# A graph attention layer and a mixture of experts on one core: first-layer bias moved into a row of W1, second layer one block later, ranks summed on TensorE, and another order ahead of the first blocks

## The chip, the cores and the metric

One core of a Trainium2 chip runs the whole program, launched once. The metric is device time in microseconds (us), the median of several runs. Next to the times stands one profiled execution, whose trace the rows below are from.

## What is computed

The reference, cut to its core (6250 nodes of 256 values, 100000 edges, 4 heads of 64, 8 experts, top 2):

```python
def gnn(x, edge_attr, W_src, W_dst, att_src, att_dst, bias, ln_gamma, ln_beta, prelu_w, edge_index):
    h_src = (x @ W_src).reshape(n, HEADS, OUT_DIM); h_dst = (x @ W_dst).reshape(n, HEADS, OUT_DIM)
    a_src = einsum('nhc,hc->nh', h_src, att_src); a_dst = einsum('nhc,hc->nh', h_dst, att_dst)
    e = leaky_relu(a_src[src] + a_dst[dst]); p = exp(e - segment_max(e, dst)[dst])
    alpha = p / segment_sum(p, dst)[dst]
    out = segment_sum(alpha[:, :, None] * h_src[src], dst) + bias
    return prelu(layernorm(out) * ln_gamma + ln_beta)
def ffn(x, Wg, bg, bias, W1, b1, W2, b2):
    w, idx = top_k(x @ Wg + bg + bias, 2); w = softmax(w)
    h = relu(x @ W1[e] + b1[e]); y = h @ W2[e] + b2[e]
    return sum of w * y over the two experts of each row
x = x + gnn(layernorm(x), ...)
x = x + ffn(layernorm(x), ...)
```

## The kernel before

The program runs in three stages, each its own set of loops on all engines, with semaphores between them.

**First stage.** The 49 tiles of 128 rows are loaded, normalised, transposed and multiplied with the two weight matrices (each fp32 operand as a high and a low float32r part, three matmuls per product). The result goes to a table in HBM.

**Edge stage.** 98 supersteps of 1024 edges. Per superstep GpSimd gathers 8 x 128 rows of the table with indirect DMAs (L615) into one of six buffers of `msg`; VectorE makes selection matrices, scores and weighted messages; ScalarE takes the exponentials; TensorE sums the messages by node block into PSUM, and VectorE adds them into `acc`. Beside it, once in a turn of six supersteps, ScalarE loads a piece of W2 and of W1 and copies its high part, VectorE subtracts it for the low part (L745, L748), and SyncE stores W2's parts to HBM. W1's parts stay in SBUF (`w1h`, `w1l`).

**Last stage.** A table of numbered steps sets the order of every engine: each engine runs `for n in range(STEPS)` and takes what falls into step n. Seven groups of seven tiles are prepared; group g starts at `START[g]`, and its stages stand at fixed offsets. Stage 0 to 1 scale the sums and add the bias (L1234, L1245), 2 to 4 layer-norm statistics and root, 5 to 7 the normalisation (`first_norm`, L1270 and L1275, on VectorE), 8 and 9 the PReLU, 10 and 11 load x and add it (`add_x`, L1063, on GpSimd), 13 to 15 the second statistics and root, 16 and 17 the second normalisation on ScalarE (L1145). 17 to 20 transpose and gate (L1514, L1526), 21 and 22 choose two experts (`both` marks them, L1313). Then GpSimd's `count_taken` sums the marks of the tiles before (L1075), TensorE's `ranks` turns them into ranks (L1533), `places` makes row numbers `slot_i` (L1336), and GpSimd scatters the rows by expert to `x_sorted` (L1086). Rows of `x_sorted` that nobody writes are filled with zeros first (L1038).

Groups form four chunks (1, 2, 3 and 1 groups), sorted apart. From step BLK0 on, each step also handles one of 126 blocks of 128 sorted rows. For block b TensorE runs `first_layer` (bias matmul L1555 from six-row bf16 weights, then six float32r matmuls of 512 columns, L1559 to L1561) for b + 1, transposes x for b + 2 (L1544), and `second_layer` (bias L1578, twelve matmuls of 256 columns, L1583 to L1585) for b, and transposes the hidden values of b + 1 (L1571). ScalarE casts the high halves (`xTh`, `hh`) and takes the ReLU into `hpre`; VectorE subtracts the low halves (`xTl` L1399, `hl` L1405), the latter behind `prepare(n)`. SyncE loads `xb` and stores `yb`. The merges gather each row's two results, weigh and add them. All queues are in program order, so an instruction that waits holds what stands behind it on its engine.

## Time and profile before

| | |
|---|---|
| median of 3 runs | 2009.09 us (2008.68 to 2009.16) |
| the profiled execution | 2007.86 us, span of its instructions 2005.9 us |
| mean granted TensorE clock | 0.846 of 2.4 GHz |
| busy: TensorE, VectorE, GpSimd, ScalarE | 72%, 57%, 50%, 18% |

Busy shares are averages over three stages with different limits. A busy TensorE isn't one at its peak: its matmuls overlap, so that starts, not lengths, tell the pace. In a timeline the bracket gives the idle time before an instruction and what ended it.

### The profile page before, as it was taken

The numbers are of one execution on the slowest core, as the hardware profiler recorded it, in microseconds if no ns is written. First come the engines' busy times: TensorE is split into PE (matmuls) and PEld (weight loads), VectorE is DVE, ScalarE is ACT, GpSimd is POOL, SyncE is SP. The second block draws the span as 40 slices with busy tenths as digits, with TensorE's granted clock in tenths as the row PEclk, the third lists the DMA queues.
The fourth block names the chain that finished last, engine by engine and source line by source line (L and its number), as shares of the span: only waits on it lengthen the run. The fifth ranks groups of instructions, "written<-read, shape, count | busy, mean of one in ns | idle before, by whom it ended". The sixth has DMA issues, their size and how long they took to land. (4 is left out here: it accounts for less than half of the span.)

```text
span 2005.9 us, 31508 instructions
## 1 busy us (share of the span) xinstructions
PE 1440.2 (72%) x7680; PEld 1122.9 (56%) x7681; DVE 1138.2 (57%) x2565; ACT 367.5 (18%) x1069; POOL 997.3 (50%) x1066
## 2 busy tenths in 40 slices
PE   0926676577777687788888502677788898999994
PEld 0714455455555565666666401465666676777773
DVE  6665555565665676666676448577453633433343
ACT  0710000000000000000000001233233243344341
POOL 0047777777777777777777202113344303300252
PEclk9967777887878888988988855788788899999997
DMA  5245555555555555555555482223343333422474
GB/s 164 93 116 154 148 146 148 153 149 153 142 146 152 156 150 152 144 144 153 152 149 152 129 310 91 89 86 118 124 132 103 102 113 105 132 90 80 124 210 126
DMA packets 184702, 274.87 MB, mean 137 GB/s; under 512 B 41235, under 2 KB 133652, under 8 KB 184027
## 3 DMA queue, kind: packets, MB, share of 16 engines
q0 software_dynamic: 47040, 130.12, 23.7%
q1 hardware_dynamic: 128178, 133.41, 20.7%
q10 hardware_dynamic: 9324, 9.69, 1.7%
q14 instruction: 119, 0.97, 0.2%
q8 instruction: 41, 0.67, 0.1%
HBM read 202.71 MB, written 70.40 MB: 136 GB/s over the span
## 5 line engine op out<-in xcount | busy, mean ns | idle before, releaser
L615 POOL DMA_INDIRECT msg<-h_src_table,idx x784 | 754.5, 962 | 247.6 <-issue 247.6
L824 PE MATMUL ps_agg<-msg,sel_e 128*128 128x260 f32 x2336 | 650.9, 444 | 73.9 <-DVE sel_e L726 73.8
L824 PEld LDWEIGHTS ps_agg<-msg,sel_e 128*128 128x128 f32 x2336 | 514.8, 224 | 188.7 <-DVE sel_e L726 92.1
L702 DVE TENSOR_TENSOR msg<-msg,ps_w 128x2048 f32<-128x2048 f32 x98 | 223.3, 2278 | 0.3 <-ACT ps_w L625 0.3
L726 DVE SCALAR_TENSOR_TENSOR sel_e<-ps_col,block_base,dst_f 128x1024 f32<-128x1024 f32 x146 | 187.1, 1282 | 42.4 <-issue 42.4
L625 ACT ACTIVATE ps_w<-score 128x32 f32<-128x32 f32 x98 | 19.7, 201 | 950.9 <-DVE score L696 950.9
L1104 POOL DMA_INDIRECT S<-y_sorted,slot_i x84 | 80.8, 962 | 218.6 <-DMA y_sorted<-yb 147.4
L1583 PE MATMUL ps_y<-w2h,hh 128*128 x504 | 162.6, 323 | 28.6 <-DVE hl L1405 28.6
L801 PE MATMUL ps_tab<-node_parts,sel_n 128*128 x1168 | 51.6, 176 | 181.7 <-DVE sel_n L669 175.0
L1405 DVE TENSOR_TENSOR hl<-ps_t,hh 128x256 fp32r<-128x256 f32 x252 | 95.2, 418 | 135.0 <-ACT hh L1182 134.8
L669 DVE TENSOR_SCALAR sel_n<-row_b,node_id 128x1024 bf16<-128x1024 int16 x146 | 71.5, 512 | 174.4 <-issue 168.2
L1399 DVE TENSOR_TENSOR xTl<-ps_x,xTh 128x256 fp32r<-128x256 f32 x126 | 53.4, 424 | 203.3 <-ACT xTh L1169 203.2
L801 PEld LDWEIGHTS ps_tab<-node_parts,sel_n 128*128 128x128 bf16 x1168 | 38.9, 98 | 199.1 <-issue 196.6
L1584 PE MATMUL ps_y<-w2l,hh 128*128 x504 | 149.7, 297 | 0.0
L1585 PE MATMUL ps_y<-w2h,hl 128*128 x504 | 149.0, 296 | 0.0
L1086 POOL DMA_INDIRECT x_sorted<-xn,slot_i x98 | 96.3, 983 | 94.1 <-DVE slot_i L1336 66.8
L1583 PEld LDWEIGHTS ps_y<-w2h,hh 128*128 128x128 f32 x504 | 102.5, 203 | 45.4 <-issue 33.2
L1559 PE MATMUL ps_h<-w1h,xTh 128*128 x252 | 118.2, 469 | 3.1 <-DVE xTl L1399 3.1
L1163 ACT ACTIVATE hpre<-ps_h 128x512 f32<-128x512 f32 x126 | 75.3, 598 | 197.6 <-PE ps_h L1561 197.6
L1560 PE MATMUL ps_h<-w1l,xTh 128*128 x252 | 103.8, 412 | 0.0
L1561 PE MATMUL ps_h<-w1h,xTl 128*128 x252 | 103.5, 411 | 0.0
L1584 PEld LDWEIGHTS ps_y<-w2l,hh 128*128 128x128 f32 x504 | 102.6, 204 | 0.1
(193 smaller groups left out, 1882.7 us busy)
## 6 DMA issues: line engine op xcount, KB each, us to landing
row_b<-dst SPq DMA_DIRECT2D x98, 256.0 KB, 3.5
xb<-x_sorted SPq DMA_DIRECT2D x126, 128.0 KB
y_sorted<-yb SPq DMA_DIRECT2D x126, 128.0 KB, 1.7
msg<-h_src_table,idx POOLq DMA_INDIRECT x784
h<-in_W ACTq DMA_DIRECT2D x32, 256.0 KB, 2.8
w_dram<-w2s SPq DMA_DIRECT2D x32, 256.0 KB
h_src_table<-hs SPq DMA_DIRECT2D x7, 910.0 KB, 4.3
xs<-in_x SPq DMA_DIRECT2D x7, 896.0 KB, 5.6
```

Source lines behind the costliest of these rows:

```text
L615: nc.gpsimd.indirect_dma_start(out=msg[:, u, r, :], out_offset=None, in_=table, in_offset=bass.IndirectOffsetOnAxis(ap=idx[:, u, r:r + 1], ...
L702: nc.vector.tensor_tensor(h4, h4, ps_w[:, u % 2, 0:ET * HEADS].rearrange("p (r h) -> p r h", h=HEADS).unsqueeze(3) .to_broadcast([P, ET, H ...
L726: nc.vector.scalar_tensor_tensor(out=sel_e[:, slot, :, :], in0=ps_col[:, 0:P].unsqueeze(1).to_broadcast([P, ET, P]), scalar=block_base[:, ...
L824: m = nc.tensor.matmul(ps_agg[:, slot, 0:ROW], sel_e[:, slot, r, :], msg[:, u, r, :], start=r == 0, stop=r == ET - 1)
L1086: nc.gpsimd.indirect_dma_start(out=x_sorted[cc], out_offset=bass.IndirectOffsetOnAxis(ap=slot_i[:, q, t:t + 1], axis=0), in_=xn2[:, g % 2, ...
L1405: nc.vector.tensor_tensor(hl[:, part], ps_t[:, v, 0:D], hh[:, part].bitcast(F32), ALU.subtract).then_inc(hl_ready, 1)
L1559: nc.tensor.matmul(ps_h[:], high, w1h[:, e, k, :], start=False, stop=False)
L1560: nc.tensor.matmul(ps_h[:], high, w1l[:, e, k, :], start=False, stop=False)
L1561: i = nc.tensor.matmul(ps_h[:], low, w1h[:, e, k, :], start=False, stop=k == KD - 1)
L1583: nc.tensor.matmul(ps_y[:, 0:D], high, w2h[:, e, m, :], start=False, stop=False)
L1584: nc.tensor.matmul(ps_y[:, 0:D], high, w2l[:, e, m, :], start=False, stop=False)
L1585: i = nc.tensor.matmul(ps_y[:, 0:D], low, w2h[:, e, m, :], start=False, stop=m == KH - 1)
```

## The change

- **First-layer bias.** A normalised row sums to zero, so its first value can be dropped if W1's first row is subtracted from all rows of W1. The first column of `xn2` is then set to 1, and row 0 of W1 holds b1. The bias matmul of the first layer and b1's three bf16 parts go. The gate's bias goes into `wg` in the same way. In the edge stage ScalarE loads per turn the first row spread over the partitions, and two one-partition rows, and VectorE subtracts once more before the high part is copied. Six small transfers at the program's start prepare these rows.
- **Second layer one block later.** TensorE does in one step the first layer of b + 2, x of b + 3, the hidden values' transposes of b + 1 and then the second layer of b. `hh` and `hl` have two buffers. VectorE makes both low halves ahead of `prepare(n)`. `load_block` stands behind `store_block`.
- **Ranks on TensorE.** `count_taken` goes. TensorE sums the marks with six more small matmuls (at a chunk's end seven further ones); VectorE keeps the count of earlier groups.
- **Other order.** START, BLK0, MERGE_STEP and ORDER_STEP are new, stages from 5 on are renumbered. The first normalisation is seven activations on ScalarE and two passes on VectorE (`affine`). x of group 0 is loaded first of all, and groups 0 and 1 are added on VectorE. ScalarE's queue loads W2, then stores and loads the second bias. The zero fills move to the start of the edge stage, and `store_w2` from u = 5 to u = 2.

```diff
-START = [0, 13, 20, 27, 34, 41, 62]
-BLK0 = START[0] + 27
...
-ORDER_STEP = [38, 52, 53, 90, 91, 92, 94]
+START = [0, 11, 19, 28, 36, 45, 60]
+BLK0 = START[0] + 28
...
+ORDER_STEP = [37, 47, 49, 74, 75, 76, 90]
...
+        pair = [v.rearrange("(e k) n -> e k n", k=KD) for v in (first_rows, less_rows, row0_in)]
+        for k in range(KD):
+            act.dma_start(pair[0][:, k, :], W1[:, 0, :]).then_inc(fold_out, 16)
+        act.dma_start(pair[1][:, 0, :], x[N:N + 2 * NX, :].rearrange("(e a) n -> e (a n)", a=2)).then_inc(fold_out, 16)
+        act.dma_start(pair[1][:, 1, :], W1[:, 0, :]).then_inc(fold_out, 16)
+        act.dma_start(pair[2][:, 0, :], b1).then_inc(fold_out, 16)
+        act.dma_start(pair[2][:, 1, :], W1[:, P, :]).then_inc(fold_out, 16)
...
+        for cc in range(CHUNKS3):
+            sp.dma_start(x_sorted[cc][NX * REGION[cc]:NX * REGION[cc] + NX * P, :].rearrange("(a q) d -> a q d", q=16),
+                         x[N:N + 16, :].unsqueeze(0).to_broadcast([NX * P // 16, 16, D])).then_inc(zero_out, 16)
...
-                if u == 5:
+                if u == 2:
...
+            if behind == 2 and u == 1:
+                act.wait_ge(w2_in, i * 16 + 16)
+                nc.scalar.copy(w2s[:, 0, :], h32[:, 0, :]).then_inc(w2_high, 1)
+            if behind == 2 and u == 2:
+                hold(act, w2_low, i + 1, act_passed)
+                act.dma_start(h32[:, 0:1, :], W1_rows[:, bass.ds(i, 1), :]).then_inc(w1_in, 16)
+            if behind == 2 and u == 4:
+                hold(act, w2_out, i * 32 + 32, act_passed)
+                act.dma_start(w2s[:, 1:2, :].bitcast(F32), first_rows[bass.ds(i, 1), :].partition_broadcast(P)).then_inc(less_in, 16)
+                hold(act, w1_in, i * 16 + 16, act_passed)
+                act.dma_start(h32[0:1, 0, :], row0_in[bass.ds(i, 1), :]).then_inc(row0_ready, 16)
+            if behind == 2 and u == 5:
+                hold(act, less_in, i * 32 + 16, act_passed)
+                act.dma_start(w2s[0:1, 1, :].bitcast(F32), less_rows[bass.ds(i, 1), :]).then_inc(less_in, 16)
+            if behind == 2:
+                weigh(*ahead(s, u, i, 2)[:2])
+            if behind == 2 and u == 5:
+                act.wait_ge(w1_shifted, i + 1)
+                nc.scalar.copy(w1h[:].rearrange("p e k n -> p (e k) n")[:, bass.ds(i, 1), :], h32[:, 0:1, :]).then_inc(w1_high, 1)
...
-                                        w1h[:].rearrange("p e k n -> p (e k) n")[:, bass.ds(i, 1), :].bitcast(F32), ALU.subtract).then_inc(w1_used, 1)
+                dve.wait_ge(row0_ready, i * 16 + 16)
+                dve.wait_ge(less_in, i * 32 + 32)
+                nc.vector.tensor_tensor(h32[:, 0, :], h32[:, 0, :], w2s[:, 1, :].bitcast(F32), ALU.subtract).then_inc(w1_shifted, 1)
...
+            if behind == 2 and u == 5:
+                dve.wait_ge(w1_high, i + 1)
+                nc.vector.tensor_tensor(w1l[:].rearrange("p e k n -> p (e k) n")[:, bass.ds(i, 1), :], h32[:, 0:1, :],
+                                        w1h[:].rearrange("p e k n -> p (e k) n")[:, bass.ds(i, 1), :].bitcast(F32), ALU.subtract).then_inc(w1_used, 1)
...
-        if n == 1:
-            sp.wait_ge(vec_in, 64)
-            for cc in range(CHUNKS3):
-                sp.dma_start(x_sorted[cc][NX * REGION[cc]:NX * REGION[cc] + NX * P, :].rearrange("(a p) d -> p a d", p=P),
-                             vec[:, 0:1, :].to_broadcast([P, NX, D])).then_inc(zero_out[cc], 16)
...
         b = block_of(n)
         if b is not None:
-            if b + 2 + XB < NBLK:
-                load_block(b + 2 + XB)
             store_block(b)
+            if b + 3 + XB < NBLK:
+                load_block(b + 3 + XB)
...
-    def count_taken(g):
-        pool.wait_ge(both_ready, g + 1)
-        if g:
-            pool.wait_ge(rank_done, g)
-            if g in FIRST_GROUP:
-                nc.gpsimd.memset(taken[:, 0, :], 0.0)
-            else:
-                nc.gpsimd.tensor_copy(taken[:, 0, :], taken[:, TG, :])
-            pool.drain()
-        for j in range(TG):
-            i = nc.gpsimd.tensor_tensor(taken[:, j + 1, :], taken[:, j, :], both[:, j, :], ALU.add)
-            if j < TG - 1:
-                pool.drain()
-        i.then_inc(taken_ready, 1)
...
-    act.wait_ge(bpart_ready, 1)
-    for part in range(3):
-        act.dma_start(b1_dram[part].rearrange("(p c) -> p c", c=32), bpart[:, part, 0:32]).then_inc(bpart_out, 16)
-        act.dma_start(b2_dram[part].rearrange("(p c) -> p c", c=16), bpart[:, part, 32:48]).then_inc(bpart_out, 16)
-    act.wait_ge(bpart_out, 96)
-    act.wait_ge(zeroed, 1)
-    act.dma_start(bias_rows[0:3, :], b1_dram).then_inc(bias_in, 16)
-    act.dma_start(bias_rows[3:6, 0:NX * D], b2_dram).then_inc(bias_in, 16)
+    act.dma_start(wg0[:], Wg[0, :].partition_broadcast(P)).then_inc(small_in, 16)
+    act.dma_start(gate_b[:, 0, :], bg.unsqueeze(0)).then_inc(small_in, 16)
+    act.dma_start(gate_b[:, 1, :], gbias.unsqueeze(0)).then_inc(small_in, 16)
+    def load_w2():
+        for g in range(DIRECT, GRP):
+            act.wait_ge(sums_out[g], 16)
+        act.wait_ge(scaled, DIRECT)
+        for part, weights in enumerate((w2h, w2l)):
+            for v in range(2):
+                half = slice(v * NX // 2, (v + 1) * NX // 2)
+                act.dma_start(weights[:, half, :, :].bitcast(F32), w2_dram[:, part, half, :, :]).then_inc(w2_loaded, 16)
+    def load_biases():
+        act.wait_ge(bpart_ready, 1)
+        for part in range(3):
+            act.dma_start(b2_dram[part].rearrange("(p c) -> p c", c=16), bpart[:, part, :]).then_inc(bpart_out, 16)
+        act.wait_ge(bpart_out, 48)
+        act.dma_start(bias_rows[:], b2_dram).then_inc(bias_in, 16)
+    def first_norm(g, lo, hi):
+        if lo == 0:
+            act.wait_ge(n1_ready, g + 1)
+        for j in range(lo, hi):
+            nc.scalar.activation(S[:, g % 3, j, 0:D], S[:, g % 3, j, 0:D], ACT.Identity,
+                                 bias=nmr1[:, j:j + 1], scale=rstd[:, 0, j:j + 1]).then_inc(n1_done, 1)
...
+        if n == 2:
+            load_w2()
+            load_biases()
+        g = stage_group(n, 5)
+        if g is not None:
+            first_norm(g, 0, 4)
+        g = stage_group(n, 6)
+        if g is not None:
+            first_norm(g, 4, TG)
...
         b = block_of(n)
         if b is not None:
+            if b + 3 < NBLK:
+                x_high(b + 3)
             if b + 1 < NBLK:
-                hidden(b + 1)
+                hidden_high(b + 1)
             if b + 2 < NBLK:
-                x_high(b + 2)
+                hidden(b + 2)
             y_out_of_bank(b)
-        g = stage_group(n, 22)
+        g = stage_group(n, 23)
         if g is not None:
             exponential(g)
-        if b is not None and b + 1 < NBLK:
-            hidden_high(b + 1)
...
+    def affine(g, k):
+        if k == 1:
+            dve.wait_ge(n1_done, TG * (g + 1))
+        dve.drain()
+        nc.vector.tensor_tensor(S[:, g % 3, :, 0:D], S[:, g % 3, :, 0:D], row(k, TG), (ALU.mult, ALU.add)[k - 1])
...
+    def add_x(g):
+        dve.wait_ge(x3_in, 16 * (g + 1))
+        dve.drain()
+        o = S[:, g % 3, :, 0:D]
+        nc.vector.tensor_tensor(o, o, x_buffer(g), ALU.add).then_inc(x1_ready, 1)
...
-        nc.vector.tensor_tensor(logit[:], ps_g[:, 0:TG * NX].rearrange("p (t e) -> p t e", e=NX),
-                                gate_b[:, 0, :].unsqueeze(1).to_broadcast([P, TG, NX]), ALU.add)
+        nc.vector.tensor_copy(logit[:], ps_g[:, 0:TG * NX].rearrange("p (t e) -> p t e", e=NX))
...
+        if g in LAST_GROUP:
+            nc.vector.memset(taken[:], 0.0)
+        else:
+            nc.vector.tensor_reduce(many[:], both[:].rearrange("p t e -> p e t"), AX.X, ALU.add)
+            dve.drain()
+            nc.vector.tensor_tensor(taken[:], taken[:], many[:], ALU.add)
...
         b = block_of(n)
-        if b is not None and b + 2 < NBLK:
-            x_low(b + 2)
+        if b is not None:
+            if b + 3 < NBLK:
+                x_low(b + 3)
+            if b + 1 < NBLK:
+                hidden_low(b + 1)
...
-        if b is not None and b + 1 < NBLK:
-            hidden_low(b + 1)
...
     def ranks(g):
-        pe.wait_ge(taken_ready, g + 1)
-        at = ps_g[:, 64:64 + TG * NX]
-        nc.tensor.matmul(at, before[:], both[:].rearrange("p t e -> p (t e)"), start=True, stop=False)
-        i = nc.tensor.matmul(at, ones_b[:], taken[:, 0:TG, :].rearrange("p t e -> p (t e)"), start=False, stop=True)
+        pe.wait_ge(both_ready, g + 1)
+        at = ps_g[:, 64:64 + TG * NX].rearrange("p (t e) -> p t e", e=NX)
+        nc.tensor.matmul(at, before[:], both[:], start=True, stop=False)
+        for t in range(TG - 1):
+            nc.tensor.matmul(at[:, t + 1:TG, :], ones_b[:], both[:, t:t + 1, :].to_broadcast([P, TG - 1 - t, NX]), start=False, stop=False)
+        i = nc.tensor.matmul(at, ones_b[:], taken[:].unsqueeze(1).to_broadcast([P, TG, NX]), start=False, stop=True)
         if g in LAST_GROUP:
-            i = nc.tensor.matmul(ps_g[:, 128:128 + NX], ones_b[:], taken[:, TG, :], start=True, stop=True)
+            for t in range(TG):
+                nc.tensor.matmul(ps_g[:, 128:128 + NX], ones_b[:], both[:, t, :], start=t == 0, stop=False)
+            i = nc.tensor.matmul(ps_g[:, 128:128 + NX], ones_b[:], taken[:], start=False, stop=True)
         i.then_inc(rank_done, 1)
...
         if b:
             pe.wait_ge(hpre_ready, b)
-        nc.tensor.matmul(ps_h[:], ones6[:, 0, :], bias_rows[:].rearrange("q (e n) -> q e n", n=HID)[:, e, :], start=True, stop=False)
         pe.wait_ge(xl_ready, b + 1)
         for k in range(KD):
             high, low = xTh[:, k * P:(k + 1) * P], xTl[:, k * P:(k + 1) * P]
-            nc.tensor.matmul(ps_h[:], high, w1h[:, e, k, :], start=False, stop=False)
+            nc.tensor.matmul(ps_h[:], high, w1h[:, e, k, :], start=k == 0, stop=False)
...
         b = block_of(n)
         if b is not None:
-            if b + 1 < NBLK:
-                first_layer(b + 1)
             if b + 2 < NBLK:
-                x_columns(b + 2)
+                first_layer(b + 2)
+            if b + 3 < NBLK:
+                x_columns(b + 3)
...
         if n == BLK0 - 1:
-            pe.wait_ge(bias_in, 32)
-            pe.wait_ge(w2_loaded, 64)
+            pe.wait_ge(bias_in, 16)
             x_columns(0)
             first_layer(0)
             x_columns(1)
             hidden_columns(0)
+            first_layer(1)
+            x_columns(2)
+            pe.wait_ge(w2_loaded, 64)
         if b is not None:
-            second_layer(b)
             if b + 1 < NBLK:
                 hidden_columns(b + 1)
+            second_layer(b)
```

How this moves instructions. On TensorE, in the middle of the blocks, the start of a step stood before like this (`ps_t` hidden values' transposes, `ps_h` first layer, `ps_x` x):

```order
L1571 MATMUL ps_t<-ident,hpre 128x128 x4
L951 TENSOR_LOAD btab
L1555 ISA
L1555 MATMUL ps_h<-bias_rows,ones 128x512
L1559 ISA
L1559 MATMUL ps_h<-w1h,xTh 128x512
L1560 REGISTER_ALU
L1560 MATMUL ps_h<-w1l,xTh 128x512
L1561 MATMUL ps_h<-w1h,xTl 128x512
```

and now:

```order
L1630 MATMUL ps_y<-w2l,hh 128x256
L1631 MATMUL ps_y<-w2h,hl 128x256
L983 TENSOR_LOAD btab
L1605 ISA
L1605 MATMUL ps_h<-w1h,xTh 128x512
L1606 REGISTER_ALU
L1606 MATMUL ps_h<-w1l,xTh 128x512
L1607 MATMUL ps_h<-w1h,xTl 128x512
```

The bias matmul is gone, and the first layer follows the second layer's last product, not the transposes. The rest of the step stood before, from x on:

```order
L1544 MATMUL ps_x<-ident,xb 128x128 x2
L1578 ISA
L1578 MATMUL ps_y<-bias_rows,ones 128x256
L1583 REGISTER_ALU
L1583 MATMUL ps_y<-w2h,hh 128x256
```

and now:

```order
L1607 MATMUL ps_h<-w1h,xTl 128x512
L1591 MATMUL ps_x<-ident,xb 128x128 x2
L1617 MATMUL ps_t<-ident,hpre 128x128 x4
L1624 ISA
L1624 MATMUL ps_y<-bias_rows,ones 128x256
L1629 REGISTER_ALU
L1629 MATMUL ps_y<-w2h,hh 128x256
```

The transposes of the hidden values now stand between x and the second layer.

On ScalarE, from the last stage's bias stores to the first gate:

```order
L1132 DMA b_dram<-bpart 128x32
L1133 DMA b_dram<-bpart 128x16
L1132 DMA b_dram<-bpart 128x32
L1133 DMA b_dram<-bpart 128x16
L1132 DMA b_dram<-bpart 128x32
L1133 DMA b_dram<-bpart 128x16
L1136 DMA bias_rows<-b_dram 3x4096
L1137 DMA bias_rows<-b_dram 3x2048
L1145 ACTIVATE xn<-S,nmr,rstd 128x256 x7
```

and now (`w2h`, `w2l` are W2's parts, S the sums of a group):

```order
L1132 DMA gate_b<-in_bg 1x8
L1133 DMA gate_b<-in_gbias 1x8
L1142 DMA w2h<-w_dram 128x4096 x2
L1142 DMA w2l<-w_dram 128x4096 x2
L1147 DMA b_dram<-bpart 128x16 x3
L1149 DMA bias_rows<-b_dram 3x2048
L1155 ACTIVATE S<-S,nmr,rstd 128x256 x14
L1164 ACTIVATE xn<-S,nmr,rstd 128x255 x7
```

The loads of W2 stand ahead of the bias stores, and the activations of two groups' first normalisation behind them.

## Rows read from the trace of the kernel before

**Rows 1.** Page and costliest groups, edge stage: count | busy, mean | idle before, cause
```profile
L615 POOL DMA_INDIRECT msg<-h_src_table,idx x784 | 754.5, 962 | 247.6 <-issue 247.6
...
L745 DVE TENSOR_TENSOR w2s<-h,w2s 128x512 fp32r<-128x512 f32 x16 | 11.1, 695 | 0.0
```

**Rows 2.** Busy time by stretch: engines, granted TensorE clock, DMA share, GB/s
```profile
122.00:1143.00 1021.00, 742.08 (x3700) 571.63 (x3700) 638.04 (x963) 50.42 (x228) 754.50 (x784) 0.83 0.53 147
...
1266.00:1600.00 334.00, 263.41 (x1377) 209.29 (x1376) 197.82 (x666) 109.77 (x297) 111.70 (x128) 0.83 0.33 107
1600.00:1977.00 377.00, 366.18 (x2168) 283.61 (x2167) 147.06 (x420) 150.83 (x422) 86.57 (x93) 1.00 0.40 121
```

**Rows 3.** Chain of waits in one block: start, length, what
```profile
1801.52 0.44 PE ps_t L1571 x4
1801.96 0.32 PE ps_h L1555
1802.28 0.43 PE ps_h L1559
1802.71 0.23 PE ps_h L1560
...
1804.10 0.21 PE ps_y L1578
1804.31 0.32 PE ps_y L1583
1804.62 0.12 PE ps_y L1584
...
1806.37 0.32 PE ps_h L1555
```

**Rows 4.** TensorE's waits, 1262 to 1960 us: total, times, longest
```profile
PE ps_x L1544 <- DMA xb<-x_sorted: 38.0, 3, 29.0
PE ps_y L1583 <- DVE hl L1405: 28.1, 11, 5.2
PE ps_g L1533 <- POOL taken L1075: 24.4, 6, 4.6
PE ps_g L1526 <- DVE slot_i L1336: 7.5, 3, 2.5
PE ps_g L1526 <- DVE btab L1374: 6.2, 1, 6.2
```

**Rows 5.** Timeline of TensorE, two blocks with a gate of two tiles
```profile
1642.99 0.38 PE L1555 MATMUL ps_h<-bias_rows,ones 6*128 x1
...
1648.62 0.39 PE L1555 MATMUL ps_h<-bias_rows,ones 6*128 x1
```

**Rows 6.** Groups of VectorE, last stage
```profile
L1270 DVE SCALAR_TENSOR_TENSOR S<-S,meanvar,vec 128x256 f32<-128x256 f32 x49 | 21.0, 476 | 0.3
...
L1245 DVE TENSOR_TENSOR S<-S,vec 128x1792 f32<-128x1792 f32 x7 | 14.2, 2028 | 0.6
```

**Rows 7.** Timeline of VectorE: low half, and a group's second choice
```profile
1230.76 0.20 DVE L1290 TENSOR_REDUCE top<-logit 128x7 f32<-128x56 f32 x1
...
1232.28 0.21 DVE L1313 TENSOR_TENSOR both<-pick 128x56 bf16<-128x56 f32 x1
...
1802.24 0.76 DVE L1405 TENSOR_TENSOR hl<-ps_t,hh 128x256 fp32r<-128x256 f32 x2 [1.42 <-ACT hh L1182]
```

**Rows 8.** Timeline at the start of the last stage
```profile
1169.07 0.17 DVE L90 SCALAR_TENSOR_TENSOR rstd<-roots,root_i 128x7 f32<-128x7 f32 x1
...
1200.71 2.56 DVE L1252 BATCH_NORM_STATS2 stats<-S 128x6 f32<-128x256 f32 x7 [21.05 <-POOL S L1063]
...
1239.86 3.72 DVE L1336 TENSOR_SCALAR slot_i<-slot_f 128x14 int32<-128x14 f32 x1
```

**Rows 9.** DMA issues, 1130 to 1262 us: KB each, median us to landing
```profile
w2l<-w_dram SPq DMA_DIRECT2D x2, 2048.0 KB, 18.9
...
b_dram<-bpart ACTq DMA_DIRECT2D x3, 8.0 KB, 18.5
```

More of the change, by code:

```diff
@@ L1108, in _ @@
                 for n in range(STEPS):
-                    g = stage_group(n, 11)
-                    if g is not None:
+                    g = stage_group(n, 12)
+                    if g is not None and g >= DIRECT:
                         add_x(g)
-                    g = stage_group(n, 22)
-                    if g is not None:
-                        count_taken(g)
                     for part in range(4):
-                        g = stage_group(n, 24 + part)
+                        g = stage_group(n, 25 + part)
                         if g is not None:
@@ L1503, in _ @@
             def _(pe):
-                e_reg = [pe.alloc_register(f"expert{u}") for u in range(2)]
-                expert = [None, None]
+                e_reg = [pe.alloc_register(f"expert{u}") for u in range(3)]
+                expert = [None, None, None]
                 def columns(g, lo, hi):
```

223 lines of the change are left out of this document (105 added, 118 removed).

## The prediction

> **What bounds the kernel now.** I read the stretches first, then the waits of the stretch that the change touches, then the chain of waits inside one undisturbed block, then the first 60 us of the last stage.
>
> The program has three stages. In the second one, over the edges (122 to 1143 us), GpSimd issues 784 indirect gathers, one every 962 + 316 ns, with nothing named as the cause of its idle time [rows 1]: 784 x 1.28 = 1003 of 1021 us. TensorE is busy for 742 us and VectorE for 638 us there [rows 2]. So GpSimd's descriptor work is the bound, and what the other engines gain or lose there counts only beyond their slack: per turn of six supersteps 61.3 us on GpSimd against 45 us on TensorE and 39 us on VectorE.
>
> The blocks of the expert layers run from 1266 to 1977 us, 711 us in two halves [rows 2]. The second half is TensorE without a gap at full clock. There one block takes 1806.37 - 1801.96 = 4.41 us, every piece of it TensorE's own [rows 3]. In the first half TensorE is busy 263 of 334 us at a granted 0.83 [rows 2], and waits [rows 4]: for VectorE's `hl` 28.1 us, for GpSimd's count `taken` 24.4, for `slot_i` and the block table 7.5 + 6.2, for `xb` 38.0 of which 29.0 are the very first wait. That is 75 us inside the stretch. I can now rebuild it: 126 x 4.41 = 556; the gate of two tiles lengthens a block from 4.41 to 1648.62 - 1642.99 = 5.63 [rows 5], so 21 pairs x 1.22 = 26 for groups 1 to 6; waits 75; sum 657. The 54 us missing from 711 are the half clock: 0.83 over 334 us is some 114 us (334 x 0.17 x 2) at 1.2 instead of 2.4 GHz, and half of that is lost when TensorE has work.
>
> **The change, part by part.**
>
> *First-layer bias.* The bias matmul has a chain piece of 0.32 us, and the first matmul behind it 0.43 where the later ones of the same shape take 0.23 to 0.24 [rows 3]. The same pair stands in the second layer (0.21, then 0.32 against 0.12). Both times it is the switch to and from the six-row bf16 weights; the register load ahead of the first layer isn't it, since the second layer has none. Without the bias matmul a block is 4.41 - 0.32 - 0.19 = 3.90 us. I take that, as the new neighbour, the last second-layer matmul, is of the same kind as the weights that follow; the other bound is 4.09, if the 0.43 stays. 126 x 3.90 = 491, that is 64 us less.
>
> The Trainium skill (TensorE: Matmul & The Clock Gate, Step-by-step: what each phase is for) says that weight loads are pulled ahead of running matmuls unless row groups conflict, so that they cost nothing; by that alone only the streaming of 512 columns would go, 0.21 us a block, and the sum would save 27 us here and not 64. The rows decide for me.
>
> *Second layer one block later, low halves ahead of `prepare`.* TensorE no longer reads `hl` in the step in which VectorE makes it behind that step's preparation. But a block is now shorter (3.9), and VectorE's work of a step hardly is. The normalisation falls from 14 instructions of 0.48 us per group to two of 2.03 [rows 6], 2.7 us less, while two groups get back an addition of 2 us. Groups in flight together still put two or three passes of 2 us into one step. I leave the 28 us of `hl` waits as they are (bounds 5 and 45).
>
> *Ranks on TensorE.* The count of seven dependent GpSimd additions goes; TensorE waits for `both` directly. In today's block `hl` is done 1.5 us after the transposes began (1801.52 to 1803.00) [rows 3, 7]; one cast more stands ahead of it now, 0.4; the second choice takes 1232.49 - 1230.76 = 1.7 [rows 7]: `both` at 3.6. TensorE's next step begins at 0.44 + 0.21 + 0.32 + 11 x 0.12 = 2.3 [rows 3]: 6 waits of 1.3 us = 8 instead of 24.4. The six to fourteen small matmuls are 1 us per group, 6 us.
>
> *Other order.* Groups start 8 or 9 steps apart, not 7, so a group's gate no longer falls into the step in which its forerunner's places are made: 7.5 + 6.2 go. The wait for the second chunk's first rows stays: 14 scatters of the gathers' pace, 1.28 [rows 1] = 18 us, landing and load 4, against two steps of TensorE: I take 12 instead of 9.
>
> *ScalarE.* It takes over seven activations a group, four and three ahead of a step's own work. At full pace it is busy 151 of 377 us [rows 2], so it has room on average; what hurts is that the hidden values of a block wait behind them. 42 activations priced as VectorE's passes (0.48) [rows 6] are 20 us if none is hidden, 0 if all are; I take 9.
>
> Waits: 28 + 8 + 12 + 9 = 57 instead of 75. The clock loss I scale with them: 54 x 57 / 75 = 41. Stretch now: 491 + 26 + 6 + 57 + 41 = **621 us, 90 less**.
>
> *Start of the last stage.* Before, VectorE stood idle for 21.05 us until GpSimd had added x, whose load was queued on SyncE behind the zero fills [rows 8]. x of group 0 is now loaded at the start and the fills lie in the edge stage, so that wait goes. A new one takes its place: ScalarE issues the 8 MB of W2, then three small bias stores in the same queue, waits for these, and only then normalises group 0. W2's parts landed about 19 us after issue at 1161, and the small stores beside them 18.5 us after theirs [rows 9]. So ScalarE is free at about 1182, not at 1169.2 where the first root is done [rows 8]. From there: activations 3.7, two passes 4.2, two of PReLU 4.2, addition 2.1, each priced as its neighbour of the same shape [rows 6]: x1 at 1197 against 1200.7. Group 1's preparation, started two steps earlier, stands ahead of group 0's and takes the 3.6 us back; `slot_i` no longer takes 3.72 us beside a GpSimd addition [rows 8], which gives 3.4, of which the other order costs 1. Blocks begin **2 us earlier** (bounds 15 earlier, if the small stores land in 9; 8 later).
>
> *Edge stage.* 4 MB of zero fills run beside the first gathers; TensorE and VectorE have about 16 us of slack a turn. W1's rows are shifted by one more subtraction a turn (0.69 us, as that of w2s [rows 1]) and three more small loads on ScalarE's queue. Covered by GpSimd: 0 (bounds -1 and +12). The same holds for the six transfers at the very start, behind x. Tail: unchanged.
>
> **Sum:** -90 - 2 = -92. The profiled execution took 2007.9 us (span 2005.9); 2007.9 - 92 = 1916, and the median of the runs is 1.2 above that execution: **1917 us**.
>
> **Rivals.**
> 1. *The gap stays* (0.43 in the first layer, now from another cause): 126 x 0.19 = 24 us more, 1941. Against it: the repeated switch in the second layer. Chance 0.2. By the skill's rule above it would be 1917 + 37 = 1954.
> 2. *Looser than I think:* the extra block of lead swallows the VectorE waits; waits 25, clock 18: 55 less, 1862. For it: VectorE is busy only 198 of 334 us [rows 2]. Chance 0.2.
> 3. *VectorE or ScalarE becomes the bound of the first half:* 48 steps at 6.2 instead of 5.6 us, 29 more: 1946. Chance 0.12.
> 4. *Slower:* the edge stage loses GpSimd's pace. ScalarE now waits there for the spread row and for VectorE's shift, and the exponentials of the next superstep are queued behind. It decides from 16 + 92 / 16 = 22 us of delay per turn; at 25 us it costs 16 x 9 = 144, 2061 us. Against it: each load is issued a superstep (10 us) ahead of its use. Chance 0.03.
> 5. *It does nothing:* the time saved in blocks is waited off at a chunk's first rows: 2000 to 2010. Only chunk 1's scatter is close; 0.02.
>
> My forecast has the remaining 0.43. A measurement of this kernel tells about 0.2% (4 us) from no change. Range: 1872 to 1962 takes in rivals 1 and 3, most of 2, and the bounds of the start. Faster 0.94, same 0.02, slower 0.04.
>
> **What would show it.** Right: TensorE's period in an undisturbed block 3.90 (rival 1: 4.09); no wait for `taken`, short ones for `both`; no waits of the gate for `slot_i`; ScalarE's first normalisation at about 1182 behind the small stores; first block at about 1264; edge stage ending within 2 us of before. Wrong: a GpSimd wait for `msg_used`, a chunk wait over 20 us, or a first half of blocks still above 310 us.

## The result, and the profile after

The changed kernel took **1973.1 us** (median of 4 runs, 1972.0 to 1976.0) against 2009.1 for the kernel before: ratio 0.982, interval 0.981 to 0.984. It is faster, by 36 us (1.8%) where 92 were forecast, and lies outside the range.

The profiled execution took 1976.0 us. Its borders beside those of before:

| us | before | after | forecast for after |
|---|---|---|---|
| last stage begins | 1143.9 | 1153.9 | 1143.9 |
| first transposes of a block | 1265.8 | 1273.6 | 1264 |
| last product of the last block | 1977.3 | 1944.3 | 1885 |
| blocks, from first to last | 711.5 | 670.7 | 621 |
| span | 2005.9 | 1974.0 | 1914 |

So of the 60 us that its span lies above the forecast, 10 arise in the edge stage, 50 in the blocks, and none in the 120 us between them. The stretches of the changed kernel (columns as in [rows 2]: busy time of TensorE, its weight loads, VectorE, ScalarE, GpSimd, then granted clock, DMA share, GB/s):

```profile
122.00:1143.00 1021.00, 729.37 (x3690) 562.80 (x3691) 648.65 (x978) 53.94 (x228) 759.89 (x784) 0.84 0.55 153
1274.00:1944.00 670.00, 568.28 (x3473) 472.10 (x3472) 343.59 (x1025) 276.26 (x747) 196.28 (x173) 0.91 0.39 121
```

An undisturbed block in the chain of waits (start, length, what):

```profile
1857.01 0.22 PE ps_x L1591 x2
...
1857.66 0.21 PE ps_y L1624
1857.88 0.32 PE ps_y L1629
1858.19 0.12 PE ps_y L1630
...
1859.50 0.23 PE ps_h L1605
...
1860.90 0.22 PE ps_x L1591 x2
```

From x's transposes to the next ones it is 1860.90 - 1857.01 = 3.89 us, where [rows 3] gave 4.41. The first layer's first matmul takes 0.23 us, as its followers: the 0.43 has gone with the bias matmul, and the second layer's pair (0.21, then 0.32 against 0.12) is still there.

What TensorE waited for in the blocks (total, times, longest; the first wait for `xb`, 29.9 us, lies ahead of the first block):

```profile
PE ps_x L1591 <- DMA xb<-x_sorted: 53.6, 6, 29.9
PE ps_h L1605 <- DVE xTl L1437: 33.7, 13, 10.7
PE ps_h L1605 <- ACT hpre L1182: 22.2, 9, 6.6
PE ps_q L1557 <- ACT xn L1164: 8.1, 4, 5.5
PE ps_g L1576 <- DVE both L1345: 7.5, 6, 2.1
PE ps_g L1569 <- ACT xTg L1172: 2.9, 1, 2.9
```

The first wait aside, that is 23.7 + 33.7 + 22.2 + 8.1 + 7.5 + 2.9, with 3.0 of smaller ones 101 us, where [rows 4] had 75 and the forecast 57. `taken`, `slot_i` and `btab` have gone, as forecast. What is left over, 671 - 490 - 26 - 6 - 101 = 48 us, I put down to the clock as the prediction did (41 forecast).

The start of the last stage, in order of time:

```profile
1173.23 1.37 ACTq L1147 DMA_DIRECT2D b_dram<-bpart  x3
...
1193.11 3.55 ACT L1155 ACTIVATE S<-S,nmr,rstd 128x256 f32<-128x256 f32 x7 [60.67 <-DMA b_dram<-bpart]
...
1205.18 2.02 DVE L1320 TENSOR_TENSOR S<-S 128x1792 f32<-128x1792 f32 x1
...
1273.58 0.66 PE L1591 MATMUL ps_x<-ident,xb 128*128 128x128 f32 x2 [29.87 <-DMA xb<-x_sorted]
```

ScalarE's first normalisation waited until 1193.1 for the small stores that it issued from 1173.2. From the stage's begin to x1 and to the first block it takes 53 and 119.7 us.

### The profile page after: what moved, and what is told of

It reads as the page before. It is cut to its first block and busy times, and to the rows that moved or that the text cites. A ratio compares the mean times of both kernels' runs of the same rounds, so it can differ in the third digit from the quotient of the medians.

```text
span 1974.0 us, 31614 instructions
## 1 busy us (share of the span) xinstructions
PE 1370.0 (69%) x7624; PEld 1096.3 (56%) x7625; DVE 1149.4 (58%) x2517; ACT 397.2 (20%) x1118; POOL 988.2 (50%) x1007
## 5 line engine op out<-in xcount | busy, mean ns | idle before, releaser
L849 PE MATMUL ps_agg<-msg,sel_e 128*128 128x260 f32 x2336 | 640.6, 439 | 76.7 <-DVE sel_e L747 76.7
L849 PEld LDWEIGHTS ps_agg<-msg,sel_e 128*128 128x128 f32 x2336 | 507.8, 221 | 187.5 <-DVE sel_e L747 94.3
L1093 POOL DMA_INDIRECT x_sorted<-xn,slot_i x98 | 109.2, 1114 | 324.7 <-DVE slot_i L1368 297.1
L1605 PE MATMUL ps_h<-w1h,xTh 128*128 x252 | 110.7, 439 | 58.3 <-DVE xTl L1437 33.7
L1630 PE MATMUL ps_y<-w2l,hh 128*128 x504 | 145.5, 289 | 0.0
L1631 PE MATMUL ps_y<-w2h,hl 128*128 x504 | 144.8, 287 | 0.0
L1629 PEld LDWEIGHTS ps_y<-w2h,hh 128*128 128x128 f32 x504 | 97.9, 194 | 16.1 <-issue 2.2
L1631 PEld LDWEIGHTS ps_y<-w2h,hl 128*128 128x128 f32 x504 | 98.7, 196 | 0.0
L1630 PEld LDWEIGHTS ps_y<-w2l,hh 128*128 128x128 f32 x504 | 98.6, 196 | 0.0
```

Source lines behind the costliest of these rows:

```text
L849: m = nc.tensor.matmul(ps_agg[:, slot, 0:ROW], sel_e[:, slot, r, :], msg[:, u, r, :], start=r == 0, stop=r == ET - 1)
L1093: nc.gpsimd.indirect_dma_start(out=x_sorted[cc], out_offset=bass.IndirectOffsetOnAxis(ap=slot_i[:, q, t:t + 1], axis=0), in_=xn2[:, g % 2, ...
L1605: nc.tensor.matmul(ps_h[:], high, w1h[:, e, k, :], start=k == 0, stop=False)
L1629: nc.tensor.matmul(ps_y[:, 0:D], high, w2h[:, e, m, :], start=False, stop=False)
L1630: nc.tensor.matmul(ps_y[:, 0:D], high, w2l[:, e, m, :], start=False, stop=False)
L1631: i = nc.tensor.matmul(ps_y[:, 0:D], low, w2h[:, e, m, :], start=False, stop=m == KH - 1)
```

## The experiments

The medians are of five runs (e8 and e16: eleven), timed beside the kernel before. Where a row doesn't say otherwise, the kernel is the changed one (1973.1) with the named edit. From the intervals, a difference between two rows is known to some 4 to 6 us only. e7 and e9 leave out b1, so they serve for the time alone.

| run | median, us | ratio to before | interval |
|---|---|---|---|
| e1: bias stores first | 1963.0 | 0.977 | 0.976 to 0.979 |
| e2: load ahead of store | 1963.1 | 0.977 | 0.975 to 0.979 |
| e3: merges two steps later | 1954.4 | 0.973 | 0.971 to 0.974 |
| e4: normalisations later in the step | 1957.6 | 0.974 | 0.973 to 0.975 |
| e5: pads early | 1960.9 | 0.978 | 0.976 to 0.980 |
| e6: e1 to e5 together | 1912.7 | 0.952 | 0.951 to 0.954 |
| e7: no shift of W1 | 1967.9 | 0.980 | 0.979 to 0.982 |
| e8: a bias matmul put back | 2007.1 | 0.999 | 0.998 to 1.000 |
| e9: before, without its bias matmul | 1961.9 | 0.977 | 0.976 to 0.978 |
| e10: shift of W1 one superstep earlier | 1970.4 | 0.981 | 0.980 to 0.983 |
| e11: order of a block put back | 1943.3 | 0.967 | 0.966 to 0.969 |
| e13: e6 and e10 | 1908.5 | 0.950 | 0.949 to 0.952 |
| e14: e11 with e1, e3, e5, e10 | 1913.8 | 0.953 | 0.952 to 0.955 |
| e15: e14 with e4 | 1903.4 | 0.947 | 0.946 to 0.948 |
| e16: before, merges two steps later | 2005.2 | 0.998 | 0.997 to 0.999 |

**The price of the bias matmul: e8 and e9.**

```diff
e8, first layer of the changed kernel:
+nc.tensor.matmul(ps_h[:], ones3[:], bias_rows[:, 0:HID], start=True, stop=False)
-nc.tensor.matmul(ps_h[:], high, w1h[:, e, k, :], start=k == 0, stop=False)
+nc.tensor.matmul(ps_h[:], high, w1h[:, e, k, :], start=False, stop=False)
e9, first layer of the kernel before:
-nc.tensor.matmul(ps_h[:], ones6[:, 0, :], bias_rows[:]...[:, e, :], start=True, stop=False)
-nc.tensor.matmul(ps_h[:], high, w1h[:, e, k, :], start=False, stop=False)
+nc.tensor.matmul(ps_h[:], high, w1h[:, e, k, :], start=k == 0, stop=False)
```

> The changed kernel with a three-row bias matmul of 512 columns put back ahead of the first layer (it adds rows of the second bias to the hidden values). Theory A (the switch between a three-row bf16 weight and the float32r weights costs on both sides of the matmul): an undisturbed block takes 4.41 instead of 3.90 us, and the whole is 45 to 60 us slower than the changed kernel, less where waits absorb it. Rival B (weight loads are hidden, only the 512 columns stream): 4.11 us a block, 20 to 27 us slower.

> The kernel before with one edit: its first-layer bias matmul is left out, so b1 is missing from the hidden values. Theory A (the matmul and the switch to its six rows and back cost 0.51 us a block, as 126 x 0.51 = 64 us where TensorE is the bound, and waits take back what falls beside other engines' work): block period 3.90 us in the second half, whole 35 to 50 us faster than the kernel before. Rival B (no wait grows, since VectorE's waits are set by groups and not by the block's pace): 60 us or more faster.

The chain of waits of e8, one block:

```profile
1853.60 0.32 PE ps_h L1602
1853.91 0.43 PE ps_h L1606
...
1858.01 0.32 PE ps_h L1602
```

and of e9:

```profile
1851.27 0.24 PE ps_h L1558
...
1855.17 0.23 PE ps_h L1558
```

In e8 the block is back at 1858.01 - 1853.60 = 4.41 us, with 0.32 for the bias and 0.43 for the matmul behind it. In e9 it is 1855.17 - 1851.27 = 3.90. The matmul costs 0.51 us a block in either kernel: 0.32 are its own, and 0.19 fall on the matmul behind it. Both totals show what waits take back. Put back, it cost 34 of 64 us, less than the 45 to 60 that I had expected; taken out of the kernel before, it gave 47 of 64. In e9 TensorE's waits grew, these two from 28.1 and 24.4 [rows 4], and those for `slot_i`, `btab` and `xTl` by 7 us together:

```profile
PE ps_y L1582 <- DVE hl L1405: 34.4, 16, 5.3
PE ps_g L1533 <- POOL taken L1075: 26.5, 6, 6.1
```

So **the kernel before with this one matmul gone is 11 us faster than the whole change.** But e9 drops b1 and pays nothing for it, where the change pays with the shift of W1 in the edge stage. The fair partner is e7 below, the change without that shift and without b1 (1967.9): e9 is 6 us faster than that, just clear of noise. So the other parts together gained nothing. e11 shows that this is a loss and a gain that cancel.

**The order of a block: e11.** Back to the second layer of b ahead of the transposes of b + 1, the first layer of b + 1, one block less of lead:

```diff
 TensorE:
-first_layer(b + 2); x_columns(b + 3); hidden_columns(b + 1); second_layer(b)
+first_layer(b + 1); x_columns(b + 2); second_layer(b); hidden_columns(b + 1)
 VectorE:
-x_low(b + 3); hidden_low(b + 1); prepare(n); merges
+x_low(b + 2); prepare(n); hidden_low(b + 1); merges
 ScalarE:
-x_high(b + 3); hidden_high(b + 1); hidden(b + 2); y_out_of_bank(b)
+hidden(b + 1); x_high(b + 2); y_out_of_bank(b); exponential; hidden_high(b + 1)
 SyncE:
-store_block(b); load_block(b + 3 + XB)
+load_block(b + 2 + XB); store_block(b)
```

> The changed kernel with the order of the block's work put back as in the kernel before (second layer of b ahead of the transposes of b + 1, first layer of b + 1, one block less of lead, low halves of the hidden values behind VectorE's preparation, loads ahead of stores). Theory A (what VectorE is late with only changes its name: then hl, now xTl and hpre): waits for hl come back at 25 to 35 us, those for xTl and hpre go, and the total is within 10 us of the changed kernel. Rival B (the extra block of lead is worth what it was meant to be): 20 us or more slower than the changed kernel.

Neither. It is 30 us *faster* than the changed kernel, and its blocks take 643 us. It is also 19 us faster than e9, which doesn't even pay for the shift: the ranks on TensorE, the new START table and the rest of the change were worth at least that, and the order of a block took it back. TensorE's waits in e11:

```profile
PE ps_y L1626 <- DVE hl L1443: 43.8, 21, 5.9
PE ps_x L1588 <- DMA xb<-x_sorted: 41.7, 4, 29.8
PE ps_h L1602 <- DVE xTl L1435: 15.6, 5, 7.1
PE ps_t L1614 <- ACT hpre L1182: 4.0, 4, 3.1
```

The waits for `hl` are back, larger than before (44 us), but those for `xTl`, `hpre` and the rows of a chunk fell from 33.7, 22.2 and 23.7 to 15.6, 4.0 and 11.9. The new order (the lead, and with it the loads behind the stores) shortened one wait and lengthened three others. Through what, the next four runs show, each with the lead kept.

**What the new order put in the way: e2 to e5.**

> The changed kernel with VectorE's merges (and the stores of their sums) two steps later; GpSimd's gathers stay in their step. Theory A (VectorE stands at a merge whose gather is queued on GpSimd behind scatters, and TensorE waits for the low half of x behind it): TensorE's waits for xTl fall from 33.7 to about 10 us, and with the clock that comes back the whole is 15 to 25 us faster than the changed kernel. Rival B (VectorE's own preparation work is what delays xTl, the merges only take the blame): under 5 us.

```diff
-for t in merges(n - 1):          # VectorE
+for t in merges(n - 3):
-for t in merges(n - 2):          # SyncE's stores of the sums
+for t in merges(n - 4):
```

19 us faster. In the changed kernel the timeline shows how a merge holds TensorE:

```profile
1477.63 0.96 POOL L1093 DMA_INDIRECT x_sorted<-xn,slot_i  x1 [0.30 <-issue]
...
1480.19 0.96 POOL L1111 DMA_INDIRECT back<-y_sorted,slot_i  x1 [0.30 <-issue]
...
1483.17 4.84 DVE L1452 SCALAR_TENSOR_TENSOR back<-back,wts 128x256 f32<-128x256 f32 x1 [9.95 <-DMA back<-y_sorted,slot_i]
1483.74 3.97 POOL L1085 TENSOR_TENSOR S<-S,X 128x1792 f32<-128x1792 f32 x1
...
1488.49 0.41 DVE L1437 TENSOR_TENSOR xTl<-ps_x,xTh 128x256 fp32r<-128x256 f32 x1
...
1489.15 0.79 PE L1605 MATMUL ps_h<-w1h,xTh 128*128 x1 [10.69 <-DVE xTl L1437]
```

VectorE waited 9.95 us for the gather of `back`, which GpSimd issued at 1480.19, behind a group's scatters (the last of four at 1477.63); then its addition took 4.84 us beside GpSimd's addition of x, where it takes 0.48 otherwise; `xTl`, queued behind, came 10.69 us late for TensorE. With the merges two steps later the list of waits reads:

```profile
PE ps_h L1605 <- ACT hpre L1182: 20.3, 8, 6.6
...
PE ps_h L1605 <- DVE xTl L1437: 14.2, 10, 4.2
```

`xTl` fell from 33.7 to 14.2, while `hpre` hardly moved (22.2 before the edit). In a step of 3.9 us four scatters and two gathers at 1.28 us are 7.7 us on GpSimd, so it falls behind by a step or two wherever a group is scattered.

> The changed kernel with ScalarE's two normalisations behind the hidden values' ReLU of their step instead of ahead of the block's casts. Theory A (four activations of 0.5 us ahead of the casts delay hpre by what TensorE then waits, 1.9 us each time): waits for hpre fall from 22.2 to under 8 us, 8 to 14 us faster. Rival B (the later result store delays SyncE's next load as much): no gain, and waits for xb grow.

```diff
 x_high(b + 3); hidden_high(b + 1); hidden(b + 2)
+norms(n)      # first_norm, second_norm; were at the start of the step
 y_out_of_bank(b)
```

15 us faster, a little more than expected. The first layer's waits for `hpre` (22.2 us) went altogether, and others grew:

```profile
PE ps_x L1597 <- DMA xb<-x_sorted: 57.8, 5, 29.7
PE ps_h L1611 <- DVE xTl L1443: 44.4, 21, 10.7
```

`xTl` rose from 33.7 to 44.4: a wait removed uncovered the next one. Seven activations take 3.55 us (the row at 1193.11 above), so three or four in a row at the start of a step are 1.5 to 2 us in which nothing of the block is cast; most of the waits for `hpre` were 1.9 to 2.2 us long.

> The changed kernel with load_block ahead of store_block again, as in the kernel before. Theory A (a chunk's first rows come late because SyncE begins the pad fills only behind the store of a block's result, some 2 us later in the step): the waits for xb at chunks 2 and 3 (4.5 and 6.7 us) shrink by 2 us each, with the clock back sooner: 4 to 6 us faster than the changed kernel. Rival B: no difference within 1 us, as SyncE is ready for the load early enough in either order.

```diff
-store_block(b)
 if b + 3 + XB < NBLK:
     load_block(b + 3 + XB)
+store_block(b)
```

> The changed kernel with the pad fills of chunks 2 and 3 issued by SyncE three steps after their block table is made, not in the step of the chunk's first load. Theory A (SyncE's eight issues of 6.6 us plus landing stand ahead of the chunk's first load, which the change moved behind the store): TensorE's waits for xb at about 1639 and 1850 (4.5 and 6.7 us) go, and with the clock that they cost 12 to 16 us in all. Rival B (it is the scatters or the load itself): under 4 us.

```diff
 if k == 0:
-    fill_pads(cc)
+    if cc < 2: fill_pads(cc)
+    sp.wait_ge(pads_out, 16 * NX * (cc + 1))
+for cc, due in ((2, START[5] + 28), (3, START[6] + 28)):
+    if n == due: fill_pads(cc)
```

10 and 12 us faster. SyncE's queue in the changed kernel at the last chunk's first rows:

```profile
1838.99 0.32 SPq L1029 DMA_DIRECT2D y_sorted<-yb  x1
1839.83 6.63 SPq L1012 DMA_DIRECT2D x_sorted<-vec  x8
1848.31 0.35 SPq L1024 DMA_DIRECT2D xb<-x_sorted  x1
```

The store at 1838.99 waits for the block's result, the eight pad fills begin only behind it and take 6.6 us to issue, and the chunk's first load goes out at 1848.31, landing 2.2 us later: TensorE waited 6.7 us. In e2 this wait was 3.6 us and that of chunk 2 was gone; in e5 that of chunk 3 was gone, and chunk 2's stayed at 5.2, so there it is not the fills. I had expected both to go. With both edits (e6) 3.8 us were left at chunk 2, so what holds its first rows stays open. The gain of e2 was larger than expected (10 for 4 to 6), which its waits (8.4 us less for `xb`) nearly account for.

**The small stores behind W2: e1.**

> The changed kernel with one edit: ScalarE stores and loads the second bias ahead of W2's four loads, not behind them. Theory A (the first normalisation waited for small stores queued behind 8 MB): the three stores land within some 4 us of issue instead of 18.7, ScalarE's first activation moves from 1193.1 to about 1180, x1 of group 0 from 1207 to about 1194, the first block from 1273.6 to about 1261, and the whole is 12 us faster than the changed kernel (about 1961). Rival B (what holds the first block is group 1's work on VectorE, which overlaps): under 4 us.

```diff
-load_w2()
 load_biases()
+load_w2()
```

In e1 the DMA issues of the stretch read (KB each, median us to landing):

```profile
b_dram<-bpart ACTq DMA_DIRECT2D x3, 4.0 KB, 1.5
```

The three stores landed 1.5 us after issue, not 18.7, ScalarE's first normalisation began at 1179.5, not 1193.1, and the first block began at 1259.9, 13.7 us earlier; the total fell by 10. In the kernel before, the stores went through another queue than W2 and took 18.5 us all the same [rows 9]: what counted was that they were issued behind 8 MB, not in which queue.

**Together: e6.**

> The changed kernel with all five edits together: bias stores first, load ahead of store, merges two steps later, normalisations later in the step, pads early. If the five waits are independent the gains so far (10, 10, 19, 15, and 12 expected for the pads, of which 6 overlap with load first) add to 60: about 1913. If they hide each other (a wait removed uncovers the next, as VectorE's xTl rose from 34 to 44 us once ScalarE's hpre went): 1925 to 1935.

1912.7, so the gains (10, 10, 19, 15, 12: 66) add but for 6 us, which is within their noise. The profiled executions, one of each kernel, show more overlap: there the blocks of e2 to e5 were 17, 18, 14 and 14 us shorter than the changed kernel's, 63 in all, and those of e6 46 (e13, with the same last stage: 52). So in the blocks some of these waits do hide each other.

**The edge stage: e7, e10, e13.** e7 leaves out the shift of W1 in the edge stage (and with it b1):

```diff
-the three loads of first_rows, row0_in and less_rows in a turn
-act.wait_ge(w1_shifted, i + 1)
+act.wait_ge(w1_in, i * 16 + 16); act.wait_ge(w2_out, i * 32 + 32)
-dve.wait_ge(row0_ready, ...); dve.wait_ge(less_in, ...)
-nc.vector.tensor_tensor(h32[:, 0, :], h32[:, 0, :], w2s[:, 1, :]..., ALU.subtract)
```

> The changed kernel without the shift of W1 in the edge stage: the three small loads of a turn and VectorE's subtraction are left out (W1 keeps its first row, b1 is not put in, so the first layer's values lack both). Theory A (the 10 us by which the edge stage ends later, 5.7 of GpSimd's gathers and 4.4 of VectorE's backlog behind the last gather, come from that work): last stage begins at about 1144 instead of 1153.9, the whole 9 to 11 us faster than the changed kernel. Rival B (the zero fills and the earlier store of W2's parts slow the gathers): under 3 us.

The last stage began at 1143.9, exactly as before, and GpSimd's gathers kept the pace of before: the 4 MB of zero fills, still there, cost nothing. Against the changed kernel's 1153.9 the shift costs 10 us. Over all profiles it is 9: the stage began at 1143.8 to 1146.5 in the four kernels without a shift (before, e7, e9, e16), at 1150.5 to 1156.4 in the nine with it where the change has it. Its place shows at the turn's end on VectorE. Before:

```profile
571.79 0.69 DVE L748 TENSOR_TENSOR w1l<-h,w1h 128x512 f32 x1
576.34 0.96 DVE L669 TENSOR_SCALAR sel_n<-row_b,node_id 128x1024 bf16<-128x1024 int16 x2 [3.86 <-issue]
```

and after:

```profile
574.88 0.69 DVE L770 TENSOR_TENSOR h<-h,w2s 128x512 f32<-128x512 f32 x1
576.45 0.69 DVE L783 TENSOR_TENSOR w1l<-h,w1h 128x512 f32 x1 [0.88 <-ACT w1h L661]
580.83 0.88 DVE L690 TENSOR_SCALAR sel_n<-row_b,node_id 128x1024 bf16<-128x1024 int16 x2 [3.68 <-issue]
```

The bracket (3.86 and 3.68 us) is idle time for which the profile names nothing; as it stands once a turn, at its end, I read it as the jump back of the unrolled loop. Ahead of it stand now the shift, the round trip to ScalarE's cast (0.88 us of waiting) and the low half, all behind the last score. From one turn's large pass over `msg` to the next it is 14.6 us at this place before and 15.7 after. The median moved by 5 us only (1967.9), where 9 to 11 were expected. The two profiled executions differ by the whole 10.8 us (spans 1974.0 and 1963.2), and their blocks take the same time, so the missing 5 are spread between runs: nothing later waited the gain off.

e10 moves the shift one superstep earlier, where no such pause follows, and ScalarE's cast of the high half ahead of the exponentials (the latter not shown):

```diff
-if behind == 2 and u == 4:   # loads of first_rows, row0_in
+if behind == 2 and u == 3:
-if behind == 2 and u == 5:   # load of less_rows; VectorE's subtraction
+if behind == 2 and u == 4:
```

> The changed kernel with the shift of W1 one superstep earlier in the turn (VectorE's subtraction in the fifth of six supersteps, its loads each one earlier, the cast of the high half ahead of the exponentials). Theory A (in the last superstep of a turn VectorE's work stands in a row ahead of the loop's jump, and the subtraction and the round trip to ScalarE lengthen it by 1.3 us a turn): the turn boundary returns to about 13 us, the last stage begins 4 to 8 us earlier than in the changed kernel, and the whole is as much faster. Rival B (VectorE's added 0.7 us costs the same wherever it stands, by holding GpSimd's gathers): under 2 us.

> The five edits together (1912.7 us) and the earlier shift of W1. If the edge stage gives back 4 to 8 us as expected of the earlier shift alone, and nothing later waits it off: 1905 to 1909. If not: 1912.

From one large pass to the next it is 14.6 us again in e10, as in the kernel before (I had expected about 13). The last stage began at 1146.0 and 1146.4 in these two, and at 1148.7 and 1150.7 in e14 and e15 below: 1147.9 on average, against 1153.3 with the shift where the change has it. The totals fell by 2.7 us (e10) and 4.2 (e13 against e6), neither clear of noise. So by the profiles a good half of the shift's cost comes back; the totals agree, but don't show it by themselves.

**Is the lead worth anything, once the rest is mended: e14, e15 against e13.**

> The changed kernel with the old order of a block's work (as e11) and bias stores first, merges two steps later, pads early, the shift of W1 earlier. Theory A (the extra block of lead costs 30 us only through the places that it gave the merges, the loads and ScalarE's normalisations, all of which are mended in e13): within 8 us of e13, 1901 to 1916. Rival B (the lead is harmful by itself): 1885 or less. Rival C (once VectorE's merges no longer block, the lead pays): 1920 or more.

> As e14, with ScalarE's normalisations between the cast of x and the result's copy instead of at the start of a step. Theory A (in the old order TensorE waits for VectorE's hl and hardly for ScalarE, 4 us of hpre in e11): within 4 us of e14. Rival B (ScalarE's place decides here too): 8 us or more faster than e14.

e14 is 5 us above e13, and e15, 10 us below e14, is the fastest kernel of all: 1903.4, ratio 0.947. The place of ScalarE's normalisations matters in the old order too, as rival B said and against what I expected. TensorE's waits in e13 (new order; the first wait for `xb` ahead of the blocks isn't in this window):

```profile
PE ps_h L1615 <- DVE xTl L1447: 23.2, 16, 4.3
PE ps_x L1601 <- DMA xb<-x_sorted: 19.1, 3, 13.4
PE ps_g L1586 <- DVE both L1355: 14.0, 6, 5.5
```

and in e15 (old order; 29.8 of `xb` lie ahead of the blocks):

```profile
PE ps_y L1636 <- DVE hl L1453: 44.3, 21, 5.9
PE ps_x L1598 <- DMA xb<-x_sorted: 43.0, 4, 29.8
PE ps_g L1583 <- DVE both L1353: 3.2, 6, 1.0
```

Where one has 23 us of `xTl`, 14 of `both` and 8 for ScalarE's `xn`, the other has 44 of `hl` and 3 of `both`. The blocks take 619 us in e13 and 620 in e15; e6, whose last stage is e13's, took 625, so one profile tells no finer. The extra block of lead is worth nothing, or costs the 5 us by which e13 is slower. The 30 us of e11 came, nearly all, from the places that the new order gave merges, loads and normalisations.

**Were the merges in the way before: e16.** The edit of e3 on the kernel before.

> The kernel before with its merges on VectorE two steps later and nothing else. Theory A (the merges' waits for gathers queued behind scatters held TensorE only once the order of the block was changed): within 4 us of the kernel before. Rival B (they were part of the 28.6 us of waits for hl and would have been there to see): 8 us or more faster than the kernel before.

```profile
PE ps_g L1533 <- POOL taken L1075: 42.0, 7, 13.3
PE ps_y L1583 <- DVE hl L1405: 26.4, 11, 5.2
...
1240.08 0.23 PE L1533 MATMUL ps_g<-both,before 128*128 128x56 bf16 x1 [13.35 <-POOL taken L1075]
```

4 us faster, and `hl` as good as unchanged (28.1 in [rows 4]). The 42.0 us for `taken` take in group 0's wait of 13.35 us, which lies ahead of the blocks; the kernel before has it too (13.34 us, ahead of the window of [rows 4]). Inside the blocks `taken` is 28.6 us, with 24.4 before.

So in the kernel before the merges were hardly in TensorE's way: its waits for `xTl` were 3.1 us in all, where the changed kernel has 33.7. The order of the block explains a part of that. With the old order put back, but all other parts of the change kept, they are 15.6 us (e11), and 1.5 in e14, where the merges come later too (beside the edits of e1, e5 and e10). What in the other parts (START, the steps of the merges, the ranks) brings the 15.6, no run shows.

## Why the prediction was wrong

The direction was right, the size wrong by more than half, and the range too narrow: 1973.1 lies above its end. What failed is the term of the waits in the blocks: 57 us in the sum, 101 measured, above all through the step *Second layer one block later*.

- **Bias matmul: right in the block's time.** 3.90 us forecast, 3.89 measured. The 0.19 us behind it went too, so rival 1 fell. e8 and e9 show 0.51 us both ways. That the 0.19 is the switch between the narrow bf16 weights and the others is argued: neither their three or six rows nor their data type was varied by itself. The Trainium skill (TensorE: Matmul & The Clock Gate, Step-by-step: what each phase is for) says that weight loads are pulled ahead of running matmuls when the row groups don't conflict, or when the load goes to the background weight buffer. With every load hidden so, the prediction's estimate leaves 0.21 us a block; the traces show 0.51, and no run here shows which condition isn't met.
- **Second layer later, low halves first: the step that failed most.** I left VectorE's waits at 28 us and priced the new order at nothing else. Measured: 33.7 for VectorE, 33.2 for ScalarE (`hpre`, `xn`, `xTg`) where I had 9, and 23.7 for `xb` where I had 12. The swap of `load_block` and `store_block` stands in the change's description and had no term at all; undone (e2), 7.6 of the 11.2 us at chunks 2 and 3 went. e11 shows what I had taken for neutral to be a loss: with the order of before the kernel is 30 us faster amid the other edits.
- **Merges weren't in the sum.** The prediction doesn't name them. VectorE waits there for gathers on GpSimd's queue, and `xTl` stands behind. e3 prices it at 19 us.
- **ScalarE: under-priced.** 42 activations, 20 us "if none is hidden", and I took 9. The waits for ScalarE were 33, as each also pushes the casts behind it. e4 gives 15 us of it back. Rival 3 came nearest, with 29 us more, but as a longer step throughout; the trace shows single waits, nine for `hpre` of 1.7 to 6.6 us. All waits together were 44 us above the sum's.
- **Ranks on TensorE: right.** 7.5 us of waits for `both`, 8 forecast, and `slot_i` and `btab` gone. Chunk 1's first rows: 11.8 us, 12 forecast.
- **Start of the last stage: right in sum.** 119.7 us from the stage's begin to the first block, 121.9 before: 2 us less, as forecast. ScalarE was free 39 us into the stage, 38 forecast. But I named no cheaper order; e1 shows some 14 us to be had there, 10 in the total.
- **Edge stage: wrong.** I costed the shift at 0, covered by GpSimd, from average slack per turn. It cost 9 to 10 us (e7): 0.6 us a turn, in a place where VectorE's work stands in a row with the pause at the turn's end, so that the average slack didn't cover it. The bound of +12 held it.
- **Clock: near in size, by luck.** 48 us are left over for it, 41 were forecast. The rule, 54 us scaled with the waits, would have given 54 x 101 / 75 = 73 for the waits that came. Reckoned by the granted clock, half of (1 - 0.91) x 2 x 670 is 60 us, where the kernel before had 57: it didn't fall at all.

The blocks take about the forecast's 621 us once the new waits are mended (e13: 619), but not with its terms: e13 still has 68 us of waits, not 57, and less for the clock.

What stays open: how the gain of the other parts is shared between the new START table, the ranks and the rest, of which none was run alone; and what holds chunk 1's first rows: 11.8 to 13.5 us in the kernels with the new order, 6.6 in e11, 8.0 in e15, 8.1 before.

## What to carry to other kernels

When a block gets shorter, ask of every engine in the loop what its longest row of work in one step is, and compare it with the new period, not the average share. More lead on one buffer moves each producer's place in the queues; price each place, down to a swapped load and store. And try the one part that carries the gain alone: here it gave as much as the whole, which showed that a loss was hidden in the rest.

## What the runs showed of the hardware

After TensorE's wait of 6.7 us, stretches ahead of it and behind it (the granted clock is the third column from the end):

```profile
1835.00:1843.00 8.00, 8.00 (x53) 6.73 (x52) 2.84 (x8) 3.66 (x11) 0.00 (x0) 1.00 0.27 88
...
1851.00:1855.00 4.00, 4.00 (x19) 3.44 (x18) 1.18 (x3) 1.62 (x4) 0.00 (x0) 0.50 0.11 33
1856.00:1866.00 10.00, 10.00 (x65) 8.26 (x64) 2.75 (x8) 4.54 (x14) 0.00 (x0) 1.00 0.22 67
```

Idle from 1843.9 to 1850.6, TensorE ran at half clock (1.2 GHz) for about 5 us and was back at 2.4 GHz by 1856. There a second-layer matmul took 0.21 us instead of 0.12, so the wait cost over 2 us more than its length. That fits e2 and e5, which gained 10 and 12 us while TensorE's waits for `xb` fell by 8.4 and 5.4.

VectorE's addition of 128x256 fp32 values took 4.84 us while GpSimd added 128x1792 values for 3.97 us; otherwise the same instruction took 0.48.
